# Four-layer conditioned FFN on one Trainium2 core: where the products over the mixing kernels stand in the order of TensorE, ScalarE and VectorE

## The chip, the cores and the metric

One core of a Trainium2 chip runs the whole kernel. The metric is the device time of one execution in microseconds, median of three runs.

## The reference

x is (64 batches, 32 rows, 512). Four layers follow one another, each `x = x + ffn_L(cond_L(x))`. What is computed:

```
L0: cond = grouped conv1d(x, 9 taps, 4 groups) + cond_128 @ c_weight.T + bias     ffn = x W^T + low-rank adapters
L1, L2, L3: att = softmax(MLP_L(cond_128))                       # (64, 8)
            agg_w = einsum('bk,koi->boi', att, weight)            # (64, 32, 32), a mixing kernel for each batch
            agg_b = att @ bias_k                                  # (64, 32)
            cond = einsum('boi,bih->boh', agg_w, x) + agg_b
L1 ffn: dense 512x512 + sparsemax-routed adapters;  L2 ffn: 3 experts, top 2 by batch;  L3 ffn: dense 512x512
```

The change touches `agg_w` and `agg_b` of layers 1, 2 and 3, which depend on `cond_128` alone and are computed once, near the start.

## The kernel before

**Tiling.** The 2048 rows are 16 tiles of 128 rows (4 batches each), two tiles to a group, 8 groups. Layers 0, 1 and 3 go through the groups in order; layer 2 sorts the batches by expert in between. A product in 32-bit is split: an operand is kept as a rounded high part and a low remainder, and a dense tile is 12 matmuls of 512 columns (high by low, high by high, low by high, four chunks each; `STEPS`, L359). ScalarE makes the high part (`cond_hi`, L556), GpSimd the low part (`cond_lo`, L895).

**Layer 0 by group.** Each engine runs its own list in order and waits on semaphores. For group g, TensorE (`step0`, L1453) first does the convolution of group g+1 (`cond`, L361: 16 matmuls of 64 columns for each of two tiles, out of `windows` loaded by DMA), then the two dense tiles of group g (`dense`, L394). A convolution waits for its windows and for the sum of the group before it (`c_sum`), because the bank is used again. A dense tile waits for `x_new`, which counts the tiles that VectorE has added into x (`add_out`, L705; it starts at 2), for `c_hi` and, at its ninth matmul, for `c_lo`. VectorE's `step0` (L1657) does the two `cond_sum` of group g+1 (L653), the low part of one piece of the next layer's weights (`split_lo`, L341, after ScalarE's `split_hi`, L335), then the two `add_out` of group g. ScalarE's `step0` (L1564) does the two `cond_hi` of group g+1, then `split_hi`. The first two groups stand alone (`first_of` is group 0, `pair_of(G, 0)` groups 0 and 1); groups 2 to 5 are a loop of two passes, and groups 6 and 7 stand alone again.

**SyncE's queue.** `prefetch(sp, G)` (L1076) runs for each group: it waits for the convolution and the sum of group G, then loads the row bias, the two windows and the x tiles of group G+2. Into x tiles 9 to 15 the mixing kernels are written for a while (`agg`, L1155), so from group 2 on it waits ahead of `load_x` for all five stores of them (`agg_out`, 16 * 5, L1090).

**The mixing kernels.** The softmax over 8 kernels gives `att`, split in three bands of 32 rows (`att_split`), turned by `turn_att` (L1245) and copied by `copy_att` (L1300). The kernels come by DMA, ScalarE rounds them (L1298), VectorE takes the remainders (`split_kern`, L1171). Then TensorE does `mix_biases` (L1260; three small matmuls into bank 5, and it waits for all three splits) and `mix_kernels(L)` for L = 0, 1, 2 (L1253; two matmuls of 512 columns by 64 batches each). Banks 6 and 7 serve L = 0 and L = 2, banks 3 and 5 L = 1 (`AGG_BANKS`, L1159); so L = 1 waits until the biases are copied out of bank 5 (`agg_act` 1), and L = 2 until both halves of L = 0 are (`agg_act` 2, `agg_dve` 1). ScalarE copies the biases and the first half of each product (`copy_biases`, `copy_mixed_act`), VectorE the second half (`copy_mixed_dve`). `store_mixed` (L1161) is issued from ScalarE's queue, and ScalarE waits in it for VectorE's half. The order around it, before:

```
TensorE:  conv(1), turn_att, dense(0,0), mix_biases, mix 0, mix 1, dense(0,1), mix 2, conv(2), dense(1,0), dense(1,1)
ScalarE:  copy_att, copy biases, copy mix 0, cond_hi(1), split_hi, store 0, copy 1, store 1, copy 2, store 2
VectorE:  split_kern x3, cond_sum(1), split_lo, copy mix 0, add_out(0,0), copy 1, add_out(0,1), copy 2, cond_sum(2)
```

Of the kernel before, what the change touches and what calls it, by code (L numbers as in the profile page):

```python
# [41 lines left out]
GT = 2  # L42
# [119 lines left out]
def build(nc, t):  # L162
# [13 lines left out]
    with ExitStack() as ctx:  # L176
# [934 lines left out]
        def pair_of(G, i):  # L1111

            return isinstance(G.i, int) and G.i == i

        def first_of(G):

            return pair_of(G, 0) and G.j == 0
# [7 lines left out]
        with ExitStack() as tmp:  # L1125
# [35 lines left out]
            def store_mixed(eng, L):  # L1161
                eng.wait_ge(agg_act, L + 2)
                eng.wait_ge(agg_dve, L + 1)
                if L == 2:
                    eng.dma_start(mixed3_d[:, 0:AGG], agg[:, L, :]).then_inc(agg_out, 16)
                    return
                eng.dma_start(mix_d[L], agg[:, L, 0:S * S]).then_inc(agg_out, 16)
                eng.dma_start(rowbias_d[L + 1].rearrange("(b o) -> b o", o=S), agg[:, L, S * S:AGG])\
                  .then_inc(agg_out, 16)
# [75 lines left out]
            def turn_att(pe):  # L1245

                pe.wait_ge(ident_in, 16)
                pe.wait_ge(net_dve, 4)
                for L in range(3):
                    mm = pe.transpose(ps[3][0:SPLIT, B * L:B * (L + 1)], att_split[:, L, :], ident[0:B, 0:B])  # L1250
                mm.then_inc(net_mm, 1)

            def mix_kernels(pe, L):  # L1253

                for k in range(2):
                    mm = pe.matmul(ps[AGG_BANKS[L][k]][0:B, :], attT[:, L, :], kern_split[:, L, k * D:(k + 1) * D],
                                   start=True, stop=True)
                mm.then_inc(agg_mm, 1)

            def mix_biases(pe):  # L1260

                pe.wait_ge(net_act, 4)
                pe.wait_ge(kern_lo, 3)
                for L in range(3):
                    mm = pe.matmul(ps[BIAS_BANK][0:B, L * S:(L + 1) * S], attT[:, L, :], kern_split[:, L, 2 * D:AGG],
                                   start=True, stop=True)
                mm.then_inc(agg_mm, 1)
# [38 lines left out]
            def copy_biases(act):  # L1306

                act.wait_ge(agg_mm, 1)
                act.activation(agg[:, :, 2 * D:AGG], ps[BIAS_BANK][0:B, 0:3 * S].rearrange("p (l o) -> p l o", l=3),
                               ACT.Copy).then_inc(agg_act, 1)  # L1310

            def copy_mixed_act(act, L):

                act.wait_ge(agg_mm, L + 2)
                act.activation(agg[:, L, 0:D], ps[AGG_BANKS[L][0]][0:B, :], ACT.Copy).then_inc(agg_act, 1)
# [99 lines left out]
        with nc.Block() as block:  # L1415
# [36 lines left out]
            def _(pe):  # L1452
                def step0(G):  # L1453
                    for tt in range(GT):
                        cond(pe, G.later(1), tt)
                    if first_of(G):
                        turn_att(pe)
                    pe.wait_ge(w_lo, N_L0)
                    for tt in range(GT):
                        dense(pe, G, tt, w0h, w0l)  # L1460
                        if first_of(G) and tt == 0:
                            mix_biases(pe)
                            mix_kernels(pe, 0)
                            pe.wait_ge(agg_act, 1)
                            mix_kernels(pe, 1)
                    if first_of(G):
                        pe.wait_ge(agg_act, 2)
                        pe.wait_ge(agg_dve, 1)
                        mix_kernels(pe, 2)


                EARLY, MIDDLE, LATE = range(8), range(8, 11), range(11, len(STEPS))
# [90 lines left out]
            def _(act):  # L1563
                def step0(G):  # L1564
                    pieces = pieces_of(G)
                    if first_of(G):
                        copy_att(act)
                        copy_biases(act)
                        copy_mixed_act(act, 0)
                    for tt in range(GT):  # L1570
                        ahead_act(act, G, [tt])
                    for p in pieces:
                        split_hi(act, *p)
                    if first_of(G):
                        store_mixed(act, 0)
                        for L in (1, 2):
                            copy_mixed_act(act, L)
                            store_mixed(act, L)
# [77 lines left out]
            def _(dve):  # L1656
                def step0(G):  # L1657
                    pieces = pieces_of(G)
                    for tt in range(GT):
                        cond_sum(dve, G.later(1), tt)  # L1660
                    for n, par, _, piece in pieces:
                        split_lo(dve, n, par, piece)
                    if first_of(G):
                        copy_mixed_dve(dve, 0)
                    for tt in range(GT):
                        add_out(dve, G, tt)
                        if first_of(G):
                            copy_mixed_dve(dve, 1 + tt)

                def step1(G):  # L1670
                    link, n = linker(dve, CHAIN0 + CHAIN1 * G.g)
# [244 lines left out]
```

## Time and profile before

| what | value |
|---|---|
| median of 3 runs | 509.08 us (508.67 to 509.18) |
| the profiled execution, its own time | 503.51 us |
| its span in the profile | 501.7 us |
| TensorE busy / its granted clock, mean | 480.5 us, 96% of the span / 0.981 |
| VectorE, ScalarE, GpSimd busy | 263.2, 209.5, 215.8 us |

The span is the stretch from the first to the last instruction; the execution's own time holds 1.8 us around it. The profiled execution is 5.6 us shorter than the median of the runs. In the page, the busy time of each engine stands first, and the chain of work that ended last says which engine or transfer each stretch of the span hung on. The timeline lists instructions in order of time, equal neighbours merged; the bracket behind a row is the idle time ahead of it and who ended it.

### The profile page before, as it was taken

How to read it: one execution, taken by the hardware profiler on the slowest of the kernel's cores; microseconds unless marked ns; L12 is line 12 of the kernel's file. 1: busy time of each engine (PE TensorE's matmuls, PEld its weight loads, DVE VectorE, ACT ScalarE, POOL GpSimd, SP SyncE). 2: the span in 40 equal slices, each digit the busy share in tenths (PEclk: the TensorE clock that was granted, in tenths of full speed). 3: DMA queues.
4: the chain of work that ended last, by engine and by line, in shares of the span. 5: the costliest groups of instructions: out<-in, count | busy, mean ns of one | idle time of the engine just before them, and what ended most of it. 6: DMA issues, size and time to landing. Idle time of an engine off the chain costs nothing.

```text
span 501.7 us, 9935 instructions
## 1 busy us (share of the span) xinstructions
PE 480.5 (96%) x3092; PEld 435.4 (87%) x3092; DVE 263.2 (52%) x653; ACT 209.5 (42%) x380; POOL 215.8 (43%) x165
## 2 busy tenths in 40 slices
PE   8989999999999999989699999999999999999992
PEld 7668888899999999978599888899999889888882
DVE  2885565577777777775212234454453444733331
ACT  2632113242333322353148476454655887313310
POOL 3246647544443343432224334434244431677670
PEclk9889999999999999999799999999999999999997
DMA  7977772316666645155867787788626750023324
GB/s 279 249 274 270 214 272 73 111 32 200 226 214 206 216 137 190 63 174 177 243 211 237 252 330 244 253 325 262 219 46 218 265 217 24 13 69 83 70 65 116
DMA packets 55473, 92.04 MB, mean 183 GB/s; under 512 B 17432, under 2 KB 38552, under 8 KB 53352
## 3 DMA queue, kind: packets, MB, share of 16 engines
q1 hardware_dynamic: 54112, 85.92, 53.9%
q10 hardware_dynamic: 1312, 5.52, 3.3%
q8 instruction: 24, 0.39, 0.3%
q14 instruction: 25, 0.20, 0.2%
HBM read 72.74 MB, written 18.95 MB: 183 GB/s over the span
## 4 chain that ended last, share of the span: by engine, by line
PE 87%; DMA 4%; DVE 3%; SPq 1%; issue 1%; ACT 1%; POOL 1%; ACTq 0%; DVEq 0%; POOLq 0%
PE bank L532 20%; PE bank L550 20%; PE bank L408 16%; PE bank L420 12%; PE bank L377 6%; PE bank L370 4%; PE bank L464 3%; DMA mix_kernels<-in_kern 3%; PE bank L474 2%; PE bank L435 2%; DMA cond_f<-c_scratch 2%; DVE mix_kernels_split L1174 1%; POOL cond_lo L912 1%; DVE cond_f L667 1%; PE bank L1213 1%
## 5 line engine op out<-in xcount | busy, mean ns | idle before, releaser
L532 PE MATMUL bank<-cond_hi,w_rows 128*128 128x256 f32 x608 | 110.3, 284 | 0.0
L1813 POOL TENSOR_TENSOR act_lo<-act_f,act_hi 128x512 fp32r<-128x512 f32 x38 | 50.6, 1332 | 126.5 <-ACT act_hi L639 123.9
L895 POOL TENSOR_TENSOR cond_lo<-cond_f,cond_hi 128x512 fp32r<-128x512 f32 x48 | 72.9, 1519 | 60.8 <-ACT cond_hi L558 53.6
L550 PE MATMUL bank<-w_rows,act_hi 128*128 (+1 forms) x304 | 95.8, 396 | 0.0
L532 PEld LDWEIGHTS bank<-cond_hi,w_rows 128*128 128x128 f32 x608 | 94.8, 192 | 0.7
L532 PE MATMUL bank<-cond_lo,w_rows 128*128 128x256 f32 x304 | 86.7, 287 | 5.3 <-POOL cond_lo L912 5.3
L907 POOL TENSOR_TENSOR x_rows<-x_rows,ffn_bias 128x512 f32<-128x512 f32 (+1 forms) x48 | 62.9, 1311 | 61.3 <-DVE act_f L762 53.5
L626 ACT ACTIVATE act_f<-bank,small 128x256 f32 (+1 forms) x148 | 60.4, 471 | 49.7 <-PE bank L532 46.8
L732 DVE SCALAR_TENSOR_TENSOR x_rows<-bank,coef_pass,x_rows 128x512 f32<-128x512 f32 (+1 forms) x32 | 24.0, 751 | 92.3 <-PE bank L550 89.9
L550 PEld LDWEIGHTS bank<-w_rows,act_hi 128*128 128x128 f32 x304 | 55.8, 188 | 12.2
L558 ACT ACTIVATE cond_hi<-cond_f 128x512 fp32r<-128x512 f32 x48 | 30.1, 627 | 86.5 <-DVE cond_f L667 43.7
L408 PE MATMUL bank<-w_rows,cond_hi 128*128 128x512 f32 x248 | 65.2, 405 | 0.1
L532 PEld LDWEIGHTS bank<-cond_lo,w_rows 128*128 128x128 f32 x304 | 58.2, 192 | 6.9 <-issue 5.4
L550 PE MATMUL bank<-w_rows,act_lo 128*128 (+1 forms) x152 | 60.1, 395 | 0.0
L408 PEld LDWEIGHTS bank<-w_rows,cond_hi 128*128 128x128 f32 x248 | 46.0, 191 | 10.4 <-DVE w_rows L349 0.2
L420 PE MATMUL bank<-w_rows,cond_hi 128*128 128x384 f32 (+1 forms) x256 | 41.9, 316 | 0.0
L722 DVE TENSOR_TENSOR x_rows<-bank,x_rows 128x512 f32<-128x512 f32 (+1 forms) x31 | 21.3, 690 | 38.2 <-PE bank L408 23.3
L741 DVE SCALAR_TENSOR_TENSOR x_rows<-ffn_bias,x_rows 128x512 f32<-128x512 f32 x42 | 39.5, 979 | 0.8
L565 ACT ACTIVATE x_mix<-x_rows 128x512 f32<-128x512 f32 x32 | 19.8, 623 | 46.0 <-PE bank L377 37.1
L420 PEld LDWEIGHTS bank<-w_rows,cond_hi 128*128 128x128 f32 x256 | 38.2, 189 | 0.1
L550 PEld LDWEIGHTS bank<-w_rows,act_lo 128*128 128x128 f32 x152 | 28.6, 188 | 7.0
L408 PE MATMUL bank<-w_rows,cond_lo 128*128 128x512 f32 x124 | 34.5, 400 | 0.0
(188 smaller groups left out, 657.9 us busy)
## 6 DMA issues: line engine op xcount, KB each, us to landing
w_rows<-w_scratch SPq DMA_DIRECT2D x15, 2048.0 KB, 7.9
windows<-in_windows SPq DMA_DIRECT2D x12, 512.0 KB, 6.3
stage<-in_w SPq DMA_DIRECT2D x12, 512.0 KB, 4.8
w_scratch<-w_rows SPq DMA_DIRECT2D x6, 1024.0 KB, 5.6
cond_f<-c_scratch SPq DMA_DIRECT2D x72, 64.0 KB, 3.6
x_rows<-in_x SPq DMA_DIRECT2D x8, 512.0 KB, 7.1
x_rows<-x_scratch SPq DMA_DIRECT2D x56, 64.4 KB, 1.9
x_scratch<-x_rows SPq DMA_DIRECT2D x7, 512.0 KB, 6.3
```

The source lines that it names most:

```text
L377: mm = pe.matmul(ps[tt][:, c * P:(c + 1) * P], x_tile(tt)[:, c * P:(c + 1) * P], mix[G.j][:, tt, :], start=True, stop=True)
L408: mm = pe.matmul(ps[OUT[tt]][:, :], (ch, cl)[a][G.j][:, c, tt * P:(tt + 1) * P], (wh, wl)[w][:, c, 0:D], start=(k == 0), stop=(k == len(ST ...
L420: mm = pe.matmul(ps[bank][:, 0:hi - lo], (ch, cl)[a][G.j][:, c, tt * P:(tt + 1) * P], (l1h, l1l)[w][:, c, lo:hi], start=(k == 0), stop=(k ...
L532: mm = pe.matmul(pre_bank(p, k)[:, (f % 2) * GR:(f % 2 + 1) * GR], (w1h, w1l)[a][:, p % E2, c, f * P:(f + 1) * P], (ch, cl)[w][q % 2][:, c ...
L550: mm = pe.matmul(ps[OUT[tt]][:, :], (ah, al)[a][p % 2][:, c, tt * P:(tt + 1) * P], rhs, start=(c == 0 and (a, w) == THREE[0]), stop=(c == ...
L558: act.activation(ch[G.j][:, :, tt * P:(tt + 1) * P], cf[:, tt, :, :], ACT.Copy).then_inc(c_hi, 1)
L626: a = act.activation(out if dump is None else out.rearrange("p f r -> p (f r)"), pre_bank(p, k)[:, (f % 2) * GR:(f % 2 + 1) * GR], FUNCTIO ...
L732: dve.scalar_tensor_tensor(out=row_of, in0=ps[OUT[tt]][:, :], scalar=share_of, in1=row_of, op0=ALU.mult, op1=ALU.add).then_inc(x_new, 1)
L741: dve.scalar_tensor_tensor(out=row_of, in0=bias[:, e, :], scalar=shares[:, at + tt, e:e + 1], in1=row_of, op0=ALU.mult, op1=ALU.add).then_ ...
L895: pool.tensor_tensor(cl[G.j][:, :, tt * P:(tt + 1) * P], cf[:, tt, :, :], ch[G.j][:, :, tt * P:(tt + 1) * P].bitcast(F32), ALU.subtract).t ...
L907: pool.tensor_tensor(row, row, bias[:, G.L % 3, :], ALU.add).then_inc(xb_done, 1)
L1813: pool.tensor_tensor(al[p % 2][:, 2 * k:2 * k + 2, :], af[:, 2 * k:2 * k + 2, :], ah[p % 2][:, 2 * k:2 * k + 2, :].bitcast(F32), ALU.subtr ...
```

## The change

It moves work within the lists of three engines and adds or removes no instruction that computes. After it the order is:

```
TensorE:  conv(1), turn_att, dense(0,0), dense(0,1), mix_biases, mix 0, conv(2), mix 1, dense(1,0), mix 2, dense(1,1)
ScalarE:  copy_att, cond_hi(1), split_hi, copy biases, copy mix 0, store 0, cond_hi(2), split_hi, copy 1, store 1, copy 2, store 2
VectorE:  split_kern x3, cond_sum(1), split_lo, add_out(0,0), add_out(0,1), copy mix 0, cond_sum(2), split_lo, add_out(1,0), add_out(1,1), copy 1, copy 2
```

```diff
--- before.py
+++ after.py
@@ -1455,18 +1455,19 @@
                         cond(pe, G.later(1), tt)
                     if first_of(G):
                         turn_att(pe)
+                    elif pair_of(G, 0):
+                        pe.wait_ge(agg_act, 1)
+                        mix_kernels(pe, 1)
                     pe.wait_ge(w_lo, N_L0)
                     for tt in range(GT):
                         dense(pe, G, tt, w0h, w0l)
-                        if first_of(G) and tt == 0:
-                            mix_biases(pe)
-                            mix_kernels(pe, 0)
-                            pe.wait_ge(agg_act, 1)
-                            mix_kernels(pe, 1)
+                        if pair_of(G, 0) and G.j and tt == 0:
+                            pe.wait_ge(agg_act, 2)
+                            pe.wait_ge(agg_dve, 1)
+                            mix_kernels(pe, 2)
                     if first_of(G):
-                        pe.wait_ge(agg_act, 2)
-                        pe.wait_ge(agg_dve, 1)
-                        mix_kernels(pe, 2)
+                        mix_biases(pe)
+                        mix_kernels(pe, 0)
 
 
                 EARLY, MIDDLE, LATE = range(8), range(8, 11), range(11, len(STEPS))
@@ -1565,14 +1566,15 @@
                     pieces = pieces_of(G)
                     if first_of(G):
                         copy_att(act)
-                        copy_biases(act)
-                        copy_mixed_act(act, 0)
                     for tt in range(GT):
                         ahead_act(act, G, [tt])
                     for p in pieces:
                         split_hi(act, *p)
                     if first_of(G):
+                        copy_biases(act)
+                        copy_mixed_act(act, 0)
                         store_mixed(act, 0)
+                    elif pair_of(G, 0):
                         for L in (1, 2):
                             copy_mixed_act(act, L)
                             store_mixed(act, L)
@@ -1660,12 +1662,13 @@
                         cond_sum(dve, G.later(1), tt)
                     for n, par, _, piece in pieces:
                         split_lo(dve, n, par, piece)
+                    for tt in range(GT):
+                        add_out(dve, G, tt)
                     if first_of(G):
                         copy_mixed_dve(dve, 0)
-                    for tt in range(GT):
-                        add_out(dve, G, tt)
-                        if first_of(G):
-                            copy_mixed_dve(dve, 1 + tt)
+                    elif pair_of(G, 0):
+                        for L in (1, 2):
+                            copy_mixed_dve(dve, L)
 
                 def step1(G):
                     link, n = linker(dve, CHAIN0 + CHAIN1 * G.g)
```

## Rows read from the trace of the kernel before

**Rows 1.** The page: busy time of TensorE, and the chain that ended last by engine.
```profile
PE 480.5 (96%) x3092; PEld 435.4 (87%) x3092; DVE 263.2 (52%) x653; ACT 209.5 (42%) x380; POOL 215.8 (43%) x165
PE 87%; DMA 4%; DVE 3%; SPq 1%; issue 1%; ACT 1%; POOL 1%; ACTq 0%; DVEq 0%; POOLq 0%
```

**Rows 2.** Timeline of TensorE: start us, us, engine, line, operation [idle before <-releaser].
```profile
22.02 2.13 PE L408 MATMUL bank<-w_rows,cond_hi 128*128 128x512 f32 x8
...
26.93 0.32 PE L1265 MATMUL bank<-mix_kernels_split,att_t 96*64 96x32 f32 x3 [1.85 <-DVE mix_kernels_split L1174]
27.10 1.16 PE L1256 MATMUL bank<-mix_kernels_split,att_t 96*64 96x512 f32 x4
28.11 3.07 PE L408 MATMUL bank<-w_rows,cond_hi 128*128 128x512 f32 x8
30.98 1.63 PE L408 MATMUL bank<-w_rows,cond_lo 128*128 128x512 f32 x4
33.22 0.65 PE L1256 MATMUL bank<-mix_kernels_split,att_t 96*64 96x512 f32 x2 [0.62 <-DVE x_rows L1320]
33.71 3.68 PE L370 MATMUL bank<-conv_w,windows 128*128 128x64 f32 x32
37.20 2.11 PE L408 MATMUL bank<-w_rows,cond_hi 128*128 128x512 f32 x8
...
42.88 3.68 PE L370 MATMUL bank<-conv_w,windows 128*128 128x64 f32 x32
```

**Rows 3.** Timeline of VectorE in the same stretch.
```profile
26.82 3.49 DVE L667 TENSOR_TENSOR cond_f<-bank,rowbias 64x256 f32<-64x256 f32 x8
31.54 0.83 DVE L349 TENSOR_TENSOR w_rows<-stage,w_rows 128x518 fp32r<-128x518 f32 x1 [1.22 <-ACT w_rows L338]
32.40 0.68 DVE L1320 COPY x_rows<-bank 64x512 f32<-64x512 f32 x1
33.00 0.67 DVE L722 TENSOR_TENSOR x_rows<-bank,x_rows 128x512 f32<-128x512 f32 x1
```

**Rows 4.** Timeline of ScalarE: stores of product 1, copy and store of product 2 (ACTq: its queue).
```profile
35.12 0.48 ACTq L1167 DMA_DIRECT2D mix_scratch<-x_rows  x1
...
36.29 0.59 ACT L1315 ACTIVATE x_rows<-bank 64x512 f32<-64x512 f32 x1 [1.21 <-DVE x_rows L1320]
36.91 0.50 ACTq L1165 DMA_DIRECT2D mixed_scratch<-x_rows  x1
```

**Rows 5.** Stretches: length, busy PE, PEld, DVE, ACT, POOL, then granted clock, DMA, GB/s.
```profile
29.00:32.00 3.00, 3.00 (x9) 2.32 (x8) 1.74 (x4) 1.37 (x3) 2.71 (x3) 0.50 0.55 211
33.00:37.00 4.00, 3.78 (x32) 3.67 (x33) 3.73 (x8) 1.18 (x2) 1.72 (x2) 1.00 0.79 269
218.00:228.00 10.00, 8.16 (x53) 7.06 (x52) 8.98 (x40) 6.12 (x9) 2.57 (x2) 1.00 0.26 103
```

**Rows 6.** The two window loads of group 2: their issue, and time to landing.
```profile
L935 SPq DMA_DIRECT2D windows<-in_windows x2: 424/424/424, 22.4 to 22.8; - x2
DMA to landing us min/median/max: 6.3/6.7/7.1
```

**Rows 7.** SyncE's queue: its issues from 42 us on (start us, us, line, operation).
```profile
42.93 0.40 SPq L930 DMA_DIRECT2D x_rows<-in_x  x1
43.59 0.33 SPq L333 DMA_DIRECT2D stage<-in_l1row  x1
48.64 0.33 SPq L919 DMA_DIRECT2D rowbias<-rowbias_scratch  x1
49.15 0.85 SPq L935 DMA_DIRECT2D windows<-in_windows  x2
```

**Rows 8.** Issues of the first 60 us, median to landing; then the least, median, largest for x.
```profile
mixed_scratch<-x_rows ACTq DMA_DIRECT2D x1, 264.0 KB, 5.7
windows<-in_windows SPq DMA_DIRECT2D x10, 512.0 KB, 6.4
DMA to landing us min/median/max: 5.4/6.3/14.1
```

## The prediction

> **What bounds the kernel now.** I read the page's busy shares and its chain first: TensorE is busy 96% of the span, and 87% of the chain is its own instructions [rows 1]. So a microsecond counts if TensorE's list gets shorter by it, and a change that adds no matmul can only take away waits. I then read TensorE's timeline around the products over the mixing kernels. From the dense tile at 22.02 to the convolution of group 3 at 42.88 it takes 20.86 us [rows 2]. The reader should see three things in there: an idle time of 1.85 us ahead of the biases at 26.93, one of 0.62 us at 33.22, and a dense tile that takes 4.50 us (28.11 to 30.98 + 1.63) where 2.84 is usual (half of 37.20 to 42.88) [rows 2]. The third is the clock: 0.50 of full speed, the 1.2 GHz level, in 29 to 32 us, and 1.00 again in 33 to 37 [rows 5]. Last I read VectorE, because both waits name it [rows 3].
>
> **One thing decides the sum.** The splits release TensorE at 26.93, and VectorE goes from them straight to the sums of group 1 (26.82 to 30.31), waits 1.22 us for ScalarE's half of the piece, does its own from 31.54 to 32.37 and starts the first copy at 32.40 [rows 2, 3]. The third product stands behind this copy (32.40 + 0.68 = 33.08, start 33.22). So before, the slow dense tile costs nothing: at full clock it would end 1.7 us sooner and TensorE would wait until 33.2 all the same. Adding up the idle times and the slow clock (1.85 + 0.62 + 1.7 = 4.2) would come near the right size by a wrong way; I walk the new order instead.
>
> **The new order, step by step** (from [rows 2 to 4] and the landings of [rows 6]).
> 1. Both dense tiles of group 0 run back to back: 22.02 + 2 x 2.84 = 27.70. Their operands are there: they are those of the list before, and the second needs only the initial count of `x_new`.
> 2. The biases (0.17, from 26.93 to 27.10) and product 0 (0.49, the spacing 33.22 to 33.71) follow: 28.36. The splits are done by 26.82, so the 1.85 us wait is gone, with 0.9 us to spare.
> 3. Convolution of group 2. This is the late one next. Its first windows were issued at 22.4 and landed after 6.3 us, at 28.7 [rows 6]; the first sum of group 1 is done halfway through 26.82 to 30.31, at 28.56. Start 28.7, a new wait of 0.3. Its second tile needs windows at 22.8 + 7.1 = 29.9 and the second sum at 30.31, and TensorE gets there at 28.7 + 1.75 = 30.45. End 32.2 (3.49 in all, as 33.71 to 37.20).
> 4. Product 1: its wait for the bias copy is covered, since ScalarE, now behind the piece, starts it at 31.5, and it is shorter than the 0.59 of a product's copy. End 32.7.
> 5. Dense tile (1,0) waits for the third count of `x_new`, that is `add_out` of tile 0. It now stands directly behind the piece on VectorE, where the copy stood: 32.40 + 0.67 = 33.07. Start 33.1, a new wait of 0.4. Before, this count came at 33.67 and was wanted at 37.20.
> 6. Dense 2.84, product 2 0.49 (its banks: VectorE's copy ends after two `add_out`, about 34.3, wanted at 35.9), dense 2.84: 39.3.
>
> Against 42.88 that is **3.6 us** less. In words: VectorE's chain still releases TensorE at about 33.1, but the convolution of group 2 (3.49 us), which stood behind that point, now lies ahead of it in time that was idle or slow.
>
> **What is moved elsewhere.** ScalarE: copies and stores issue later. Store 0 waits for VectorE until 34.3 and takes 1.1 us of queue; `cond_hi` of group 2 stands behind it but has its sum only at 36.0, so nothing is lost. Store 1 now waits for the copy after `add_out`(1,1): TensorE ends that tile at 39.3, VectorE adds and copies (0.67 + 0.68), stores 1 issue from about 41.8. What is queued behind on ScalarE is `cond_hi` of group 3, whose convolution ends at 42.8. VectorE carries two copies (1.4 us) more in group 1's step, but its sum for group 3 is wanted only by the convolution at 48.5. I cost both at nothing; the cover is the 9.17 us step of TensorE (33.71 to 42.88), of which VectorE fills 5.7 (3.49 + 0.83 + 2 x 0.67). GpSimd's list is unchanged.
> SyncE: it waits for the fifth store ahead of `load_x` of group 4, and its whole queue stands behind. Before: issued 36.91, landed 5.7 us later at 42.6, x issued at 42.93 [rows 4, 7, 8]. After: 41.8 + 1.17 (two issues, 35.12 to 36.29) + 0.6 (copy) = 43.6, landed 49.3, x at 49.6. Behind it stand a weight piece (0.66 from issue to issue, then its own 0.4), the row bias (0.5) and the two windows of group 5 [rows 7], which issue at 51.2 and 51.6. With 6.4 us to landing [rows 8] they land at 57.6 and 58.0; TensorE wants them at 39.3 + 2 x 9.17 = 57.6 and 1.75 later. The cover of the first is gone. I take 0 and keep 1 us as the other end.
>
> **The clock.** TensorE is at 1.2 GHz from 29 us on, 2 us behind the end of its 1.85 us of idleness [rows 2, 5]. In 218 to 228 it is idle for 1.84 us (8.16 busy of 10), and the clock is 1.00 throughout [rows 5]; the 0.62 us gap was followed by full speed too [rows 2, 5]. So a gap of this size is no sure cause. After the change the large gap is gone and two of 0.3 and 0.4 us are left, among narrow matmuls; I take full clock. The other end: a slow dense tile costs 4.50 - 2.84 = 1.7 us if it is one behind the wait of step 5, and 0.9 if it is (0,1), since the waits of steps 3 and 5 then shrink; I count 1.3.
> The Trainium skill ("TensorE: Matmul & The Clock Gate", section "A second HAM failure mode: psum-queue depth-cycling") speaks against this: short idle times between groups of matmuls can make the clock go up and down with no long gap. By it two short waits are no safer than one long one, and the gain would be 1.3 us smaller. Rows 2 and 5 have short waits with and without a fall, so the trace leaves it open.
>
> **The sum.** The profiled execution's 503.51 - 3.6 = 499.9; the median of the runs is 5.6 us above that execution, and I take the difference over whole: 509.08 - 3.6 = **505.5 us**. TensorE's step of 9.17 us is one convolution and two dense tiles (3.49 + 5.68) with no idle time in it, so the shift goes on to the later stages, which start from TensorE's own products.
>
> **The rivals.**
> - *Slow clock stays* (15%). It falls somewhere in 25 to 36 us all the same. For: it fell here, and narrow matmuls and waits remain. Against: the continuous dense tiles. Gain 3.6 - 1.3 = 2.3: 506.8, and 507.2 with the larger cost.
> - *SyncE's hold shows* (10%). The windows of group 5 land up to 1 us after TensorE wants them, and TensorE idles: gain 2.6 to 3.5, middle 506.0. For: the margin worked out above. Against: 6.4 us is a median of ten, so half land sooner.
> - *The gain is swallowed* (7%). What releases a later stage is not TensorE: the transfers of layer 1 or of the sorting before layer 2 come no sooner (DMA is 4% of the chain [rows 1]). Then 508.3 to 509.3, no difference.
> - *Slower* (5%). Same place as SyncE's hold, other price. An x load took up to 14.1 us to land [rows 8]. If the last store did, issued at 43.6, it would land at 57.7, x would go out at 58.0 and the windows at 59.6, to land at 66.0, 8.4 us after 57.6: 3.6 gained, 8.4 lost, 513.9. It decides from a landing of 5.7 + 3.6 + 1.0 = 10.3 us on. Against: that 14.1 was at the start, with everything issued at once.
>
> **How the numbers follow.** The forecast has 63%, its own range 505.0 to 506.1 (gain 3.0 to 4.1: the new waits of 0.3 and 0.4 may vanish or double). Rivals: 15, 10, 7 and 5%. A measurement of this kernel can tell about 0.2%, 1.0 us. The first three cases are faster by more, 88%; swallowed is 7%; slower 5%. The range takes in the forecast and the two smaller gains: 504.8 to 507.5, the lower end being most of the new waits gone, the upper one the slow clock at its larger cost and a little of SyncE's hold.
>
> **What would show it.** In the profile after: no idle ahead of the biases; the convolution of group 2 ahead of product 1 and starting near 28.7, the dense tile (1,0) at 33.1 released by VectorE L722, the convolution of group 3 at 39.3. Granted clock 1.00 in 29 to 37, else the first rival. SyncE's wait for the stores ends at about 49, not 43; an idle time of TensorE near 57.6 released by the windows is the second. Wrong I would be if the convolution of group 3 starts later than 41, or if it starts at 39.3 and the span is not 3 us shorter.

## The result and the profile after

The changed kernel takes 501.64 us (median of 22 runs, 497.43 to 505.27), and the kernel before, timed beside it, 506.54 us (22 runs, 500.92 to 511.78). The ratio is 0.993, 95% interval 0.9903 to 0.9957, so it is faster by 0.7%, about 3.5 us; the two medians lie 4.9 us apart. The ratio and its interval use only executions within 1.5% of the fastest of their kernel, which leaves out 6 of the 22 of before and 2 of the changed kernel, while the medians use them all. The profiled execution took 500.40 us with a span of 498.6 us, 3.1 us less than the one shown before. 505.5 us had been forecast, with 504.8 to 507.5 as the range: the difference came out near the 3.6 us forecast, by the ratio and by the profiles, and the level did not. Both need an explanation.

TensorE's timeline of the changed kernel, in the stretch of [rows 2]:

```profile
21.42 2.13 PE L408 MATMUL bank<-w_rows,cond_hi 128*128 128x512 f32 x8
...
24.32 2.03 PE L408 MATMUL bank<-w_rows,cond_hi 128*128 128x512 f32 x8
...
27.12 0.30 PE L1265 MATMUL bank<-mix_kernels_split,att_t 96*64 96x32 f32 x3
27.27 0.66 PE L1256 MATMUL bank<-mix_kernels_split,att_t 96*64 96x512 f32 x2
28.76 3.79 PE L370 MATMUL bank<-conv_w,windows 128*128 128x64 f32 x32 [0.82 <-DVE cond_f L667]
32.35 0.66 PE L1256 MATMUL bank<-mix_kernels_split,att_t 96*64 96x512 f32 x2
33.33 2.11 PE L408 MATMUL bank<-w_rows,cond_hi 128*128 128x512 f32 x8 [0.32 <-issue]
...
36.21 0.62 PE L1256 MATMUL bank<-mix_kernels_split,att_t 96*64 96x512 f32 x2
36.67 2.02 PE L408 MATMUL bank<-w_rows,cond_hi 128*128 128x512 f32 x8
...
39.47 3.68 PE L370 MATMUL bank<-conv_w,windows 128*128 128x64 f32 x32
...
57.81 3.68 PE L370 MATMUL bank<-conv_w,windows 128*128 128x64 f32 x32
```

The reader should see the two dense tiles of group 0 back to back, no idle time ahead of the biases, the convolution of group 2 ahead of product 1, and the convolution of group 3 at 39.47 where it was at 42.88. VectorE, which sets 28.76 and 33.33, in its own timeline:

```profile
26.98 3.49 DVE L667 TENSOR_TENSOR cond_f<-bank,rowbias 64x256 f32<-64x256 f32 x8
31.69 0.82 DVE L349 TENSOR_TENSOR w_rows<-stage,w_rows 128x518 fp32r<-128x518 f32 x1 [1.22 <-ACT w_rows L338]
32.53 1.29 DVE L722 TENSOR_TENSOR x_rows<-bank,x_rows 128x512 f32<-128x512 f32 x2
33.74 0.67 DVE L1320 COPY x_rows<-bank 64x512 f32<-64x512 f32 x1
```

The sums, the piece and what follows stand within 0.2 us of [rows 3] at their starts, but the first thing behind the piece is `add_out`. The row of the stretch 29 to 32 us (columns as in [rows 5]) has the granted clock at 1.00, where it was 0.50, and SyncE's queue has its late stretch:

```profile
29.00:32.00 3.00, 3.00 (x29) 3.00 (x29) 1.74 (x5) 1.87 (x5) 2.56 (x3) 1.00 0.37 136
```

```profile
47.64 0.40 SPq L930 DMA_DIRECT2D x_rows<-in_x  x1
...
49.49 0.85 SPq L935 DMA_DIRECT2D windows<-in_windows  x2
```

The shift is handed on whole to layer 2: the first matmul of layer 1's dense step (L420) stands at 92.69 instead of 96.11 and the first of layer 2 (L532) at 198.73 instead of 202.16, 3.4 us sooner each. Of it 0.3 us is not seen at the end. Behind the sorting, the wait for the gathered batches ended 43.9 us after that first matmul of layer 2, against 42.9 in the profile before; a second profile of the changed kernel had 42.4. So that part differs from execution to execution of the same kernel. One place of it can be named: in the changed kernel's first profile the granted clock is at 0.50 from 218 to 220 us, and there it is 1.00 in the other two.

### The profile page after: what moved, and what is told of

The parts are those of the page before. It is cut to its first block, busy times and chain, and to the rows that moved or that the text cites. A ratio compares the mean times of both kernels' runs of the same rounds, so it can differ in the third digit from the quotient of the medians.

```text
span 498.6 us, 9935 instructions
## 1 busy us (share of the span) xinstructions
PE 480.8 (96%) x3092; PEld 436.5 (88%) x3092; DVE 262.8 (53%) x653; ACT 209.3 (42%) x380; POOL 216.4 (43%) x165
## 4 chain that ended last, share of the span: by engine, by line
PE 88%; DMA 4%; DVE 3%; POOL 1%; issue 1%; SPq 1%; ACT 1%; ACTq 0%; DVEq 0%; POOLq 0%
PE bank L532 21%; PE bank L550 20%; PE bank L408 16%; PE bank L420 12%; PE bank L377 6%; PE bank L370 4%; PE bank L464 3%; DMA mix_kernels<-in_kern 3%; PE bank L474 2%; PE bank L435 2%; DMA cond_f<-c_scratch 2%; POOL cond_lo L912 1%; DVE mix_kernels_split L1174 1%; PE bank L1213 1%; PE bank L402 1%
## 5 line engine op out<-in xcount | busy, mean ns | idle before, releaser
L532 PE MATMUL bank<-cond_hi,w_rows 128*128 128x256 f32 x608 | 111.3, 286 | 0.0
L532 PEld LDWEIGHTS bank<-cond_hi,w_rows 128*128 128x128 f32 x608 | 95.9, 194 | 0.7
L532 PE MATMUL bank<-cond_lo,w_rows 128*128 128x256 f32 x304 | 87.2, 288 | 4.7 <-POOL cond_lo L912 4.7
L408 PE MATMUL bank<-w_rows,cond_hi 128*128 128x512 f32 x248 | 64.1, 400 | 0.3 <-issue 0.3
L532 PEld LDWEIGHTS bank<-cond_lo,w_rows 128*128 128x128 f32 x304 | 58.8, 194 | 6.1 <-issue 4.8
L420 PE MATMUL bank<-w_rows,cond_hi 128*128 128x384 f32 (+1 forms) x256 | 41.8, 316 | 0.0
L420 PEld LDWEIGHTS bank<-w_rows,cond_hi 128*128 128x128 f32 x256 | 38.2, 189 | 0.1
```

Of the source, the lines that this page charges most:

```text
L408: mm = pe.matmul(ps[OUT[tt]][:, :], (ch, cl)[a][G.j][:, c, tt * P:(tt + 1) * P], (wh, wl)[w][:, c, 0:D], start=(k == 0), stop=(k == len(ST ...
L420: mm = pe.matmul(ps[bank][:, 0:hi - lo], (ch, cl)[a][G.j][:, c, tt * P:(tt + 1) * P], (l1h, l1l)[w][:, c, lo:hi], start=(k == 0), stop=(k ...
L532: mm = pe.matmul(pre_bank(p, k)[:, (f % 2) * GR:(f % 2 + 1) * GR], (w1h, w1l)[a][:, p % E2, c, f * P:(f + 1) * P], (ch, cl)[w][q % 2][:, c ...
```

## Experiments

**1. The changed kernel again.**

> The changed kernel itself, once more, for the level. The profile before put the convolution of group 3 at 42.88 us, the profile after at 39.47. Theory (VectorE's chain releases TensorE at about 33 us in both orders, and the convolution of group 2 now lies ahead of that): 39.4 to 39.6 again, 3.4 us less than before in the early part, and the same difference between the two kernels when they run on one chip, whatever the level. Rival (the forecast missed because the change gives more than 3.6 us): the difference on one chip is 5 us or more.

Its convolution of group 3 stood at 39.39 us, its profiled execution took 497.82 us, and the ratio was 0.9931 (0.9887 to 0.9975), which is 3.5 us. So the place of the shift is settled. The medians (500.94 of 12, 507.06 of the 35 runs of before) lay 6.1 us apart, though, which is on the rival's side. The size of the difference depends on how it is taken, and this experiment does not decide it. The experiments from 6 on look for the reason.

**2. Is it the idle time and the slow clock that the change removes?**

```diff
                         if first_of(G) and tt == 0:
+                            for _ in range(8):
+                                pe.matmul(ps[7][:, :], ch[0][:, 0, 0:P], w0h[:, 0, 0:D], start=True, stop=True)
                             mix_biases(pe)
```

> The kernel before, with eight matmuls of 512 columns in the 1.85 us gap ahead of the biases. Theory: TensorE's clock stays at 1.00 in 29 to 32 us, the second dense tile ends near 31 instead of 32.6, and TensorE then idles about 2.2 us until VectorE's first copy: product 2 again at 33.2, convolution of group 3 at 42.9, no change of the time (within 0.5 us). Rival (the slow clock and the idle time are what the change removed): convolution of group 3 at about 41.2, 1.7 us faster.

Timeline of TensorE (L1463 are the eight matmuls), and the stretch with the clock (columns as in [rows 5]):

```profile
24.36 2.03 PE L1463 MATMUL bank<-w_rows,cond_hi 128*128 128x512 f32 x8
27.21 0.32 PE L1265 MATMUL bank<-mix_kernels_split,att_t 96*64 96x32 f32 x3 [0.82 <-DVE mix_kernels_split L1174]
28.38 2.03 PE L408 MATMUL bank<-w_rows,cond_hi 128*128 128x512 f32 x8
30.25 1.10 PE L408 MATMUL bank<-w_rows,cond_lo 128*128 128x512 f32 x4
33.51 0.65 PE L1256 MATMUL bank<-mix_kernels_split,att_t 96*64 96x512 f32 x2 [2.17 <-DVE x_rows L1320]
```

```profile
29.00:32.00 3.00, 2.34 (x11) 1.54 (x9) 1.74 (x5) 1.65 (x3) 2.43 (x2) 1.00 0.41 152
```

The dense tile was fast and TensorE then idled 2.17 us for VectorE; the convolution of group 3 came at 43.17. The time did not move: ratio 1.0022 (0.9972 to 1.0072), medians 506.56 us (10 runs) and 507.06. The slow tile of [rows 2] was hidden behind VectorE, as the prediction had it.

**3. Product 2 alone moved** (out of group 0, between the dense tiles of group 1, with its copies).

```diff
                         if first_of(G) and tt == 0:
                             mix_biases(pe)
                             mix_kernels(pe, 0)
                             pe.wait_ge(agg_act, 1)
                             mix_kernels(pe, 1)
-                    if first_of(G):
-                        pe.wait_ge(agg_act, 2)
-                        pe.wait_ge(agg_dve, 1)
-                        mix_kernels(pe, 2)
+                        elif pair_of(G, 0) and tt == 0:
+                            pe.wait_ge(agg_act, 2)
+                            pe.wait_ge(agg_dve, 1)
+                            mix_kernels(pe, 2)
```

(Not shown: the copies and stores of product 2 on ScalarE and VectorE, which move in the same way.)

> The kernel before, with product 2 alone moved into group 1, between its dense tiles, and its copies with it. Theory: the 0.62 us wait goes, the rest of the start stays, slow tile included: convolution of group 2 at 32.6, convolution of group 3 at 42.3, 0.6 us less than before; 1.7 us more gain only if the clock does not fall. Rival (the last product is what held all the gain): convolution of group 3 below 40.

```profile
22.10 3.01 PE L408 MATMUL bank<-w_rows,cond_hi 128*128 128x512 f32 x8
...
27.49 0.32 PE L1265 MATMUL bank<-mix_kernels_split,att_t 96*64 96x32 f32 x3 [0.78 <-DVE mix_kernels_split L1174]
...
31.45 3.68 PE L370 MATMUL bank<-conv_w,windows 128*128 128x64 f32 x32
...
41.08 3.68 PE L370 MATMUL bank<-conv_w,windows 128*128 128x64 f32 x32
```

The convolution of group 2 stood at 31.45 and that of group 3 at 41.08, 1.8 us less than before. The size expected was 0.6, because it counted on a slow second tile; here the slow clock had fallen on the first tile (22 to 27 us), ahead of the wait for the splits, which swallowed it. Without the second wait a fall of the clock costs or not by where it lands. Neither the 42.3 of the theory nor the rival's place below 40 was right; that the second wait goes is what the timeline shows. The times do not tell this kernel from the changed one: the median was 501.00 us (10 runs, lowest 498.76) against 501.1, though its convolution of group 3 is 1.6 us later. Against before its ratio was 0.9974 (0.9925 to 1.0022), no difference that can be told, while the medians lie 6.1 us apart. So the whole change's advantage over product 2 alone stands in the timeline only.

**4. Biases and product 0 back between the dense tiles of group 0.**

```diff
                         dense(pe, G, tt, w0h, w0l)
+                        if first_of(G) and tt == 0:
+                            mix_biases(pe)
+                            mix_kernels(pe, 0)
...
-                    if first_of(G):
-                        mix_biases(pe)
-                        mix_kernels(pe, 0)
```

> The changed kernel with the biases and product 0 back between the dense tiles of group 0; the rest stays. Theory: the wait for VectorE's splits is back (about 1.9 us) and the clock falls as before; nothing hides either now, since the convolution follows directly: second dense tile 27.6 to 32.1, convolution of group 3 at 42.3, 2.8 us later than the changed kernel; at full clock it would be 40.6, 1.1 us later. Rival (the first wait is covered by VectorE's release at 33 us in this order too): 39.5, no loss.

Undecided. The profile fell on a late start (below): the splits were long done, so no wait came back, and from the start of the turning of `att` to the convolution of group 3 it took 18.90 us, as in the changed order (18.98 in the profile of experiment 8). The times (500.57 median, lowest 498.85) are those of the changed kernel within what 10 runs tell. No profile shows the early case.

**5. VectorE's copy ahead of `add_out`.**

```diff
+                    if first_of(G):
+                        copy_mixed_dve(dve, 0)
                     for tt in range(GT):
                         add_out(dve, G, tt)
-                    if first_of(G):
-                        copy_mixed_dve(dve, 0)
```

> The changed kernel with VectorE's copy of product 0 ahead of the add_out of group 0, as it was before. Theory (the dense tile (1,0) waits for the third count of x_new): it starts 0.6 us later, at 33.9 instead of 33.3, and the convolution of group 3 at 40.0 instead of 39.4. Rival (this order on VectorE is covered): 39.4.

```profile
33.95 2.11 PE L408 MATMUL bank<-w_rows,cond_hi 128*128 128x512 f32 x8 [0.91 <-issue]
...
40.09 3.68 PE L370 MATMUL bank<-conv_w,windows 128*128 128x64 f32 x32
```

The wait grew from 0.32 to 0.91 us and the rest followed. The profile names "issue" as the releaser; the experiment shows that it is the count of `x_new`. In the whole time 0.6 us is lost in the spread (median 499.53, 10 runs).

**6. What are the levels?** The kernel before, unchanged, in six more profiles, a to f in the order of the expectations below.

> The kernel before, unchanged, for a second profile. Its executions lie in levels: 501 to 503.5 us at a mean clock of 0.981 to 0.991, near 505.5 at 0.987, 507 to 509 at 0.970 to 0.982. The profile shown so far is of the lowest level. Theory (the upper level is a start with more of it at 1.2 GHz, among the waits that the change removes): an execution of 505 us or more has its convolution of group 3 at 46 us or later instead of 42.88, with the granted clock at 0.5 in more of 5 to 40 us. Rival (the levels come from a later stage): convolution of group 3 at 42.9 and the difference behind 200 us.

> A third profile of the kernel before, with the same two readings: theory, the convolution of group 3 carries the whole difference to 503.51 us; rival, it stands at 42.9 and the difference comes later.

> The kernel before once more, for a profile of its upper level (507 to 509 us at a mean clock of 0.970 to 0.982), in which the three runs shown with the prediction lay. A late start (first dense tile at 27.3 us instead of 22.0) has been seen to make 506; it does not account for 508.9 at 0.972. Theory: such an execution has some 10 us more at 1.2 GHz than one of 502.7 (0.972 against 0.982 of about 505 us, half speed counting half), and most of it lies ahead of 60 us, where the waits of the start are. Rival: it lies around 240 to 260 us, behind the wait for the gathered batches, which the change does not touch.

> The same once more: if it is of the upper level, theory: 10 us more at 1.2 GHz ahead of 60 us; rival: around 240 to 260 us.

> The kernel before, for a profile of the level at a mean clock of 0.973 or less (508 to 509 us), which 19 of its 105 listed executions have and none of 143 of the other kernels. Theory: the clock is at 0.5 both behind the first wait and through the convolution of group 2, convolution of group 3 at 47 us or later. Rival: the extra low clock lies behind 200 us.

> The same once more, should the other fall on another level: theory, convolution of group 3 at 47 us or later in an execution at 0.973 or less; rival, at 42.9.

| execution | us | mean clock | first dense tile | convolution of group 3 | us minus that |
|---|---|---|---|---|---|
| before, profile d | 502.58 | 0.990 | 21.80 | 43.05 | 459.5 |
| before, profile b | 502.69 | 0.982 | 21.74 | 43.19 | 459.5 |
| before, as shown | 503.51 | 0.981 | 22.02 | 42.88 | 460.6 |
| before, profile a | 505.95 | 0.987 | 27.33 | 47.38 | 458.6 |
| before, profile e | 506.32 | 0.987 | 27.26 | 47.34 | 459.0 |
| before, profile c | 507.73 | 0.978 | 21.47 | 47.66 | 460.1 |
| before, profile f | 509.14 | 0.972 | 23.37 | 48.93 | 460.2 |
| changed | 500.40 | 0.985 | 21.42 | 39.47 | 460.9 |
| changed, again | 497.82 | 0.987 | 21.90 | 39.39 | 458.4 |

The last column stays within 2.5 us while the fifth moves by 9.5: in these profiles the levels are made ahead of the convolution of group 3, and every expectation of a cause behind 200 us falls. They are made in two ways. One is a late start (a and e), in which the matmuls run at half speed through the second convolution tile (3.62 us at 12.37 us, where c has 1.95). The expectations had looked for more time at a granted clock of 0.50, and a late start does not show there (below, under the hardware). The other is a fall of the clock behind the wait for product 2, in c and f. The three runs beside the prediction lay at f's level by their times; no clock was recorded for them. The timeline of f, and two stretches with the clock:

```profile
34.46 0.72 PE L1256 MATMUL bank<-mix_kernels_split,att_t 96*64 96x512 f32 x2 [2.17 <-DVE x_rows L1320]
34.98 6.92 PE L370 MATMUL bank<-conv_w,windows 128*128 128x64 f32 x32
41.66 3.69 PE L408 MATMUL bank<-w_rows,cond_hi 128*128 128x512 f32 x8
```

```profile
12.00:16.00 4.00, 4.00 (x8) 1.98 (x8) 2.88 (x7) 1.26 (x2) 2.03 (x2) 0.50 1.18 339
...
37.00:42.00 5.00, 5.00 (x24) 5.00 (x25) 1.69 (x5) 1.22 (x2) 0.95 (x1) 0.50 0.98 371
```

Behind the second wait the clock fell, the convolution of group 2 took 6.92 us instead of 3.68, and the dense tile behind it began slow. Profile c has the same (6.93). Nothing hides TensorE there. The part of f's theory that put the other low stretch behind the first wait was wrong: it lay at 11 to 17 us, in the part that the change leaves alone.

The two waits of each profile, the first for the splits ahead of the biases, the second for VectorE's copy ahead of product 2, and where the granted clock was at 0.50 ahead of the convolution of group 3 (read in stretches of 1 us):

| profile | first wait, us | second wait, us | clock at 0.50 |
|---|---|---|---|
| as shown | 1.85 | 0.62 | 12 to 15, 29 to 32 |
| b | 2.43 | 0.61 | 13 to 15, 30 to 32 |
| c | 2.47 | 2.17 | 34 to 43 |
| f | 1.73 | 2.17 | 11 to 17, 35 to 45 |
| d | 0.69 | 2.17 | 23 to 26 |
| a | none | 1.88 | 28 to 30 |
| e | none | 1.87 | 28 to 30 |
| experiment 2 | 0.82 | 2.17 | nowhere |

A second wait of about 2 us alone was followed by no fall, four times of four (a, d, e and experiment 2). Where the first wait was 1.7 us or more the clock fell four times of four: twice behind the first, and then the slow tile ate up the second wait; twice only behind the second, and then the unhidden convolution paid. These are eight profiles, and three of the four without a fall behind the second wait had one earlier, so this is what was seen and no rule.

The table also shows that the change is not worth the same in each. In a late start only the second wait is there to be removed: from the turning of `att` to the convolution of group 3 it took 21.09 us in a (26.29 to 47.38) and 18.98 in the changed order, 2.1 us less. In the early starts of the profiles as shown the difference was 3.4 us, and against c it is 8.2 (47.66 to 39.47).

**7. Filling the waits of the kernel before.** Eight matmuls ahead of the second wait (shown); in the other kernel eight more, those of experiment 2, ahead of the first.

```diff
                     if first_of(G):
+                        pe.wait_ge(c_sum, 3)
+                        for _ in range(8):
+                            pe.matmul(ps[0][:, :], ch[0][:, 0, 0:P], w0h[:, 0, 0:D], start=True, stop=True)
                         pe.wait_ge(agg_act, 2)
```

> The kernel before, with eight matmuls of 512 columns ahead of TensorE's wait for product 2, where the shown profiles have 0.6 to 2.2 us of idleness; the first gap stays. Theory (the upper level of the kernel before comes from a fall of the clock behind this second wait, as in the profile of 507.73 us, where the convolution of group 2 took 6.93 us instead of 3.68): executions at a mean clock of 0.975 or less go, the median falls to about 503 to 505. Rival (it comes from the first gap alone): it stays as before, 505 to 507, with a third of the executions at 508 and more.

> The kernel before with eight matmuls in each of the two gaps: no long idleness between 22 and 33 us, and nothing of the order changed. Theory (part of the change's gain in the median is the upper level of before, part the convolution moved): no execution at a mean clock of 0.979 or less; the median about 503, between before (507) and the changed kernel (501); the lowest execution stays at 501. Rival (the clock has no part in the medians): 507, as before.

The executions of all kernels, sorted by what is left of the waits (the last column counts a mean clock of 0.979 or less; the runs lay on several chips, and the 22 runs of before beside the result have no clock and are left out):

| kernel | executions | lowest | median | highest | 0.979 or less |
|---|---|---|---|---|---|
| before | 113 | 500.5 | 505.8 | 512.2 | 38 |
| first wait filled | 10 | 501.2 | 506.6 | 508.1 | 0 |
| second wait filled | 12 | 502.6 | 506.3 | 509.1 | 1 |
| both filled | 12 | 501.4 | 505.3 | 510.6 | 1 |
| product 2 alone moved | 10 | 498.8 | 501.0 | 505.2 | 1 |
| changed | 34 | 497.4 | 501.1 | 505.3 | 7 |

Of the 113 executions of before 38 had a mean clock of 0.979 or less, and 2 of the 34 with a filled wait; 20 of the 113 had 0.973 or less, and no execution of any other kernel. On one chip each it was 16 of 35 against 0 of 10 for the first wait filled, and 11 of 35 against 2 of 24 for the other two. So the waits have a part in the low clock: with either one filled it is rare. The times did not fall with it, and there the expectations missed (503 to 505 for one, 503 for both). Beside the kernel before on the same chip the medians were 506.56 against 507.06 (first), 506.31 against 505.20 (second) and 505.26 against 505.20 (both), with no ratio clear of 1. That the low clock makes the median of before high is therefore not shown; on this the rival, that the clock has no part in the medians, stands. What holds the times up is open. Eight matmuls take 1.9 us, but in profiles a and e the second wait is 1.88 us, enough to take in one set of them. Only with both filled would a set lie on the path of a late start (506 + 1.9 = 508), and 509.3 to 510.6 at a clock of 0.983 to 0.984 were measured. No such execution was profiled, nor any of before at 510 to 512 us.

**8. SyncE's hold.** Four copies on ScalarE (no part of the result) ahead of the fifth store.

```diff
                             copy_mixed_act(act, L)
+                            if L == 2:
+                                for n in range(3):
+                                    act.activation(kern[:, n * AGG:(n + 1) * AGG], kern_split[:, n, :].bitcast(F32), ACT.Copy)
+                                act.activation(lora[:, :], w0h[:, 0:2, :].bitcast(F32), ACT.Copy)
                             store_mixed(act, L)
```

> The changed kernel with four copies of 1.1 us on ScalarE (no part of the result) ahead of the fifth store of the mixing kernels, which is so issued 4.3 us later, at 48.0 instead of 43.7. Theory (SyncE's queue stands behind this store, and the windows of group 5 had about 1 us to spare: landed at 56.8, wanted at 57.8): x of group 4 issued at 52, windows of group 5 landing at 61, TensorE idle 3 to 3.5 us ahead of the convolution of group 5, and that much longer in all. Rival (there is more cover): no idle time there.

The store was not held. The timeline has it going out while the copies ran:

```profile
48.08 1.07 ACT L1582 ACTIVATE mix_kernels<-mix_kernels_split 96x1056 f32<-96x1056 f32 x1
48.20 0.87 ACTq L1165 DMA_DIRECT2D mixed_scratch<-x_rows  x1
```

With a semaphore on the last copy and a wait for it, the store was held (the profile is again of a late start):

> The changed kernel with the four copies on ScalarE ahead of the fifth store, and now a wait for the last of them (before, the queue sent the store off at 48.2 while they ran). Theory: store 4.3 us later, TensorE idle 3 to 3.5 us ahead of the convolution of group 5, released by the windows, in an early start; as much in a late one, since the store moves with TensorE. Rival (more cover): no idle time there.

```profile
52.15 0.50 ACTq L1165 DMA_DIRECT2D mixed_scratch<-x_rows  x1
```

```profile
64.03 3.79 PE L370 MATMUL bank<-conv_w,windows 128*128 128x64 f32 x32 [0.69 <-DMA windows<-in_windows]
```

The chain is the one expected: store, x, windows, and TensorE idle ahead of the convolution of group 5. Its size in this late start was 0.7 us, not 3 to 3.5. The store was 3.95 us later than in the late start above (52.15 against 48.20), so the cover there is 3.3 us. The profile of the changed kernel, an early start, has less (windows out at 49.49, landed 7.3 us later at 56.8, wanted at 57.81: 1.0 us). The median was 504.65 us (10 runs) against 501.61 for the kernel without the semaphore, on another chip. That these 3 us are the wait of the early starts would fit, but no early start of this kernel was profiled.

**9. One step further: sums ahead of the splits** on VectorE, the biases and product 0 behind the convolution of group 2.

```diff
+                    if first_of(G):
+                        for L in range(3):
+                            split_kern(dve, L)
+                        add_out(dve, G, 0)
                     for n, par, _, piece in pieces:
                         split_lo(dve, n, par, piece)
...
-                        pe.wait_ge(agg_act, 1)
-                        mix_kernels(pe, 1)
+                        mix_biases(pe)
+                        mix_kernels(pe, 0)
```

> The changed kernel taken further: on VectorE the sums of group 1 and the add_out of tile 0 stand ahead of the splits of the mixing kernels, and on TensorE the biases and product 0 behind the convolution of group 2, product 1 between the dense tiles of group 1, product 2 behind them. Theory (VectorE's chain from the kernels' DMA is what holds the changed kernel at 28.7 and 33.3): convolution of group 2 at 27.2 to 27.7, set by its windows, dense tile (1,0) at 31.5 to 32, convolution of group 3 at 38.3 to 38.6, 1.0 us less than the changed kernel. Rival (the windows hold it too): convolution of group 2 at 28.7 and nothing gained.

> The kernel with the sums ahead of the splits again, since its first profile fell on a late start. In an early start, theory: convolution of group 2 at 27.2 to 27.7, of group 3 at 38.3 to 38.6. Rival: 28.7 and 39.4.

> The kernel with the sums ahead of the splits, for more times and a profile of an early start. Theory: convolution of group 3 at 38.3 to 38.6, and the lowest execution 1 us under that of the changed kernel (497.4), where the start is early; in a late start (505) both have no wait and are equal. Rival: no execution under 497.4.

Two profiles fell on late starts; the third did not:

```profile
27.74 3.76 PE L370 MATMUL bank<-conv_w,windows 128*128 128x64 f32 x32 [0.32 <-DMA windows<-in_windows]
...
38.56 3.68 PE L370 MATMUL bank<-conv_w,windows 128*128 128x64 f32 x32
```

The convolution of group 3 is 0.8 us sooner than in the changed kernel, and what releases that of group 2 is now its windows: VectorE's chain was the bound of the changed kernel here. In the time it can't be told: lowest 498.36, median 500.7 of 24 executions, against 497.43 and 501.1; the rival, no execution under 497.4, held. It does not beat the changed kernel by anything measured here.

## Why the prediction was right or wrong

**The walk through the new order** held at each place that it named. The convolution of group 2 was forecast at 28.7 and stood at 28.76, the dense tile (1,0) at 33.1 and 33.33, the convolution of group 3 at 39.3 and 39.47. One releaser was another: the convolution waited for VectorE's sum, not for the windows, which landed at about 27.6 here; the two had been reckoned 0.1 us apart. One number was right without its terms: stores 1 from about 41.8 do not follow from 39.3 + 0.67 + 0.68 = 40.65. They went out at 41.91, because VectorE did the piece of the weights until 39.92 and then both `add_out` ahead of the copy. Experiments 2 and 5 bear out the two claims it rests on, that the slow tile cost nothing and that the third count of `x_new` is the next bound.

**SyncE's hold** was put at no cost with a cover that was gone. The fifth store landed in 3.7 us instead of 5.7 and let x out at 47.64 instead of 49.6, and the windows took 7.3 instead of 6.4; 1.0 us was left. That no cost came of it owes something to luck: two landing times missed in opposite directions. The chain behind the worry is real (experiment 8).

**The clock** stayed at 1.00 there in both profiles of the changed kernel, as taken. But the prediction treated it as one fall worth 1.3 us at most, in the kernel after. In the kernel before it has a price that no row shown had: a fall behind the second wait costs 4.6 us (47.66 in profile c against 43.05 in d, with the same second wait), because the convolution there is not hidden. The rule that the prediction weighed (the Trainium skill, "TensorE: Matmul & The Clock Gate", section "A second HAM failure mode: psum-queue depth-cycling"), that short idle times between groups of matmuls can make the clock go up and down, agrees with this: a mean clock of 0.979 or less in 38 of 113 executions with both waits, and in 2 of 34 with one or both filled. It spoke for the change rather than against it, since the change took the large waits away.

**The step that failed** is the last one: "the median of the runs is 5.6 us above that execution, and I take the difference over whole". By their times those three runs (508.67 to 509.18) all lay in the level of profile f, and the profile shown in a lower one. A median of 22 runs was 506.54. Of the 3.9 us by which 505.5 missed 501.64, 2.5 us is this (509.08 - 506.54). The other 1.3 us is that the medians moved by 4.9 and not 3.6. Profiles a, c and the one shown say how that can be: the change was worth 2.1, 8.2 and 3.4 us in them, so the difference is not one number to be taken over whole. But its share in the medians is argued only. The ratio gives 3.5 us, the runs of before span 11 us, and filling the waits took the low clock away without lowering the median (experiment 7). The gap of 5.6 us between a profile and its own runs was in sight and was the warning: it was larger than the gain, and no range was given for it. With it fell the statement that a measurement of this kernel can tell 1.0 us: the same kernel's medians were 505.2 to 507.1 in sets of 13 to 35 runs.

**The rivals.** The slow clock did not stay in 25 to 36 us, in two profiles of two. 7 of 34 executions had a mean clock of 0.979 or less and took 501.6 to 503.0 us; none was profiled, so where their low stretch lay is not known. The gain was not swallowed: 3.4 us reached layer 2. Slower it was not.

## What to carry to other kernels

Where a wait is removed, walk the new order against the engine that released it: here 3.5 us of work moved ahead of a release that itself did not move, and neither the idle time nor the slow matmuls were the measure of it. When a profiled execution lies further from the median of the runs than the change is worth, the kernel has levels; list the executions with their mean clock and one early milestone each, find where they part, and forecast the difference for each level, not one level for all. A wait just ahead of unhidden matmuls can cost more than its length, because the clock may fall behind it, as in profiles c and f. And check whether a part of the change does as well: product 2 alone could not be told from the whole by time (experiment 3).

## What the runs showed of the hardware

- Equal waits end differently. Behind a second wait of 2.17 us the granted clock fell to 0.50 for some 10 us in profiles c and f, whose first waits were 2.47 and 1.73, and did not fall in d and in experiment 2, whose first waits were 0.69 and 0.82. A first wait of 1.85 was followed by a fall at 29 us in the profile shown, one of 2.47 in c was not, until the second had passed.
- In a late start the matmuls take twice as long while the granted clock reads 1.00. Below are the first convolution tile and the matmuls behind it in profile a, and the stretch with the clock; in the profile shown before the prediction the same 16 matmuls took 1.89 us and the six 0.83. The record has no change of the clock ahead of them, so a reading of 1.00 at the start of a trace is no proof of full speed; durations are the better guide. It also keeps a late start out of the mean clock (0.987 in a).

```profile
7.79 3.51 PE L370 MATMUL bank<-conv_w,windows 128*128 128x64 f32 x16
11.09 1.49 PE L1229 MATMUL bank<-net_hidden,net_pack 128*128 128x64 f32 x6
```

```profile
8.00:12.00 4.00, 4.00 (x21) 4.00 (x20) 1.91 (x6) 0.00 (x0) 0.00 (x0) 1.00 1.03 421
```

- In experiment 8 a DMA issued from ScalarE's list did not wait for the activations ahead of it (48.20 against copies from 48.08 to 52.05) until a semaphore made it (52.15).
- The same store of 264 KB landed in 4.6 to 5.7 us in the eleven profiles of before and its variants (experiments 2, 3 and 7), and in 3.0 to 3.7 us in the nine of the changed kernel and its variants. So the order moved this landing by more than it varies between executions of one order; the 5.7 us that the prediction took over was the longest of all. Why it is shorter in the changed order was not tested.
